# An attention kernel in which the causal mask is added as the first matmul of its accumulation group

### Which function is being tuned?

```python
cq = rms_norm(hidden_states @ w_qa.T, q_a_ln_w)
q = (cq @ w_qb.T).reshape(b, s, H, DQ).transpose(0, 2, 1, 3)
...
scores = jnp.einsum('bhqd,bhkd->bhqk', q_full, k_full) * scale
causal = jnp.triu(jnp.ones((s, s), dtype=bool), k=1)
scores = jnp.where(causal, -jnp.inf, scores)
attn = jax.nn.softmax(scores.astype(jnp.float32), axis=-1)
out = jnp.einsum('bhqk,bhkd->bhqd', attn, v)
...
x = x + layernorm(attention(layernorm(x)))      # then experts, a gated scan, a quantized FFN
```

### Which lines change?

In a diagonal chunk the mask matmul is issued first, with the flag that opens the accumulation group, and the three score matmuls follow without that flag. Chunks without a mask are as before. The planner's line is not touched: heads of four chunks have transposing steps after chunk one and after the last, in both kernels.

```diff
-                            pe.matmul(o, q_hi, lT_hi[:, 2, ks], start=True, stop=False)
-                            pe.matmul(o, q_hi, lT_lo[:, 2, ks], start=False, stop=False)
-                            if c == tile_at(p) // 4:
-                                pe.matmul(pS[at % 4][:, (n - 1) * P:n * P], identb[:], maskb[:], start=False, stop=False,
+                            diagonal = c == tile_at(p) // 4
+                            if diagonal:
+                                pe.matmul(pS[at % 4][:, (n - 1) * P:n * P], identb[:], maskb[:], start=True, stop=False,
                                           skip_group_check=True)
-                            pe.matmul(o, q_lo, lT_hi[:, 2, ks], start=False, stop=True).then_inc(sem("scored"), 1)
+                            pe.matmul(o, q_hi, lT_hi[:, 2, ks], start=not diagonal, stop=False, skip_group_check=diagonal)
+                            pe.matmul(o, q_hi, lT_lo[:, 2, ks], start=False, stop=False, skip_group_check=diagonal)
+                            pe.matmul(o, q_lo, lT_hi[:, 2, ks], start=False, stop=True, skip_group_check=diagonal).then_inc(sem("scored"), 1)
```

### What did one profiled run look like?

One profiled execution on the slowest core, in us unless ns is written; L12 is line 12 of the kernel. 1 busy time (PEld: TensorE's weight loads), 2 busy tenths in 40 slices (PEclk: granted clock), 3 DMA queues, 4 the chain that ended last, 5 costly groups with the idle time before them and its releaser, 6 DMA issues. The chain is left out here.

```text
span 1732.5 us, 38201 instructions
## 1 busy us (share of the span) xinstructions
PE 1568.3 (91%) x14452; PEld 1322.7 (76%) x14452; DVE 1207.4 (70%) x2600; ACT 1021.0 (59%) x2017; POOL 301.2 (17%) x743
## 2 busy tenths in 40 slices
PE   3679999999899999999999999999938999988997
PEld 1357787788788778888888888888836878866886
DVE  3847776777777677778777878787855547566564
ACT  2336665666576566667667667667624355555573
POOL 3511111211111211211121121121010012020231
PEclk9879999999999999999999999999978999999999
DMA  8000000000000000000000000000012200000000
GB/s 240 1 0 2 2 1 2 2 2 2 2 1 2 2 1 2 2 2 2 2 2 2 2 2 2 2 2 2 2 40 65 57 1 1 1 28 13 1 25 25
DMA packets 27814, 23.54 MB, mean 14 GB/s; under 512 B 9692, under 2 KB 25180, under 8 KB 27508
## 3 DMA queue, kind: packets, MB, share of 16 engines
q1 hardware_dynamic: 22324, 14.77, 3.1%
q10 hardware_dynamic: 5312, 6.33, 1.2%
HBM read 19.00 MB, written 2.10 MB: 12 GB/s over the span
## 5 line engine op out<-in xcount | busy, mean ns | idle before, releaser
L697 ACT ACTIVATE pT_hi<-pT 128x512 f16<-128x512 f32 (+3 forms) x640 | 341.2, 533 | 304.5 <-PE pT L615 303.0
L818 DVE TENSOR_TENSOR pT_lo<-pT,pT_hi 128x512 f16<-128x512 f32 (+3 forms) x640 | 387.4, 607 | 149.0 <-ACT pT_hi L697 141.9
L686 ACT ACTIVATE pr<-pS,nmx 128x512 f32<-128x512 f32 (+3 forms) x640 | 400.4, 626 | 26.1 <-DVE nmx L809 24.6
L806 DVE TENSOR_REDUCE cmx<-pS 128x1 f32<-128x512 f32 x576 | 338.7, 616 | 65.3 <-PE pS L602 59.9
L615 PE MATMUL pT<-ident,pr 128*128 128x128 f32 x2176 | 347.8, 276 | 16.4 <-DVE pT_lo L818 14.8
L615 PEld LDWEIGHTS pT<-ident,pr 128*128 128x128 f32 x2176 | 252.3, 140 | 48.6 <-ACT pr L686 24.7
L657 PE MATMUL pO<-c_hi,pT_hi 128*128 128x65 f16 x2176 | 265.6, 194 | 18.4 <-DVE O L836 17.7
L597 PE MATMUL pS<-lT_hi,qT_hi 128*128 128x512 f32 (+2 forms) x640 | 265.8, 415 | 3.0 <-ACT pr L686 3.0
L658 PE MATMUL pO<-c_lo,pT_hi 128*128 128x65 f16 x2176 | 266.4, 193 | 0.0
L659 PE MATMUL pO<-c_hi,pT_lo 128*128 128x65 f16 x2176 | 263.7, 192 | 0.0
L602 PE MATMUL pS<-lT_hi,qT_lo 128*128 128x512 f32 (+2 forms) x640 | 256.3, 400 | 0.0
(11 more groups left out here) (243 smaller groups left out, 2507.3 us busy)
## 6 DMA issues: line engine op xcount, KB each, us to landing
X<-in_x SPq DMA_DIRECT2D x4, 512.0 KB, 6.9
wo<-in_w_o ACTq DMA_DIRECT2D x1, 2048.0 KB, 14.1
out<-X SPq DMA_DIRECT2D x8, 256.0 KB, 2.0
raw<-in_wd SPq DMA_DIRECT2D x14, 128.0 KB, 2.1
raw<-in_wg SPq DMA_DIRECT2D x13, 128.0 KB, 2.8
raw<-in_wu SPq DMA_DIRECT2D x13, 128.0 KB, 2.7
wqn<-in_w_qn ACTq DMA_DIRECT2D x1, 1536.0 KB, 17.8
raw<-in_qg SPq DMA_DIRECT2D x6, 128.0 KB, 2.5
```

The lines of the kernel that those rows point to most:

```text
L686: act.activation(pr[:, at % RING, 0:n * P], pS[at % 4][:, 0:n * P], ACT.Exp, bias=nmx[:, p % 4:p % 4 + 1]).then_inc(sem("exped"), 1)
L697: act.activation(pT_hi[:, a % 4, 0:chunk[a][2] * P], src, ACT.Copy).then_inc(sem("t_hi"), 1)
L806: ch.inc(dve.tensor_reduce(cmx[:, p % 2, c:c + 1], pS[at % 4][:, 0:n * P], AX.X, ALU.max))
L818: dve.tensor_tensor(pT_lo[:, a % 4, 0:w], src, pT_hi[:, a % 4, 0:w], ALU.subtract).then_inc(sem("t_lo"), 1)
```

### What were the times without the change?

| what | us |
|---|---|
| median of three runs | 1733.1 |
| profiled execution | 1734.25 |
| its span, first to last instruction | 1732.5 |
| TensorE busy | 1568.3 (91%) |
| VectorE busy | 1207.4 (70%) |
| ScalarE busy | 1021.0 (59%) |
| GpSimd busy | 301.2 (17%) |
| attention loop | about 117 to 1246 |
| mean granted TensorE clock | 0.976 |

### What was predicted before the run?

TensorE was taken to bound the loop, with 32-bit weight loads open behind short 16-bit matmuls. 56 x 0.09 - 0.15 = 4.9 us off the median 1733.1 gave 1728.2, range 1725.4 to 1731.8.

### Faster or slower?

Run time stayed within half a per cent, down by 0.2%.

The changed kernel takes 1729.02 us (median of 16 runs, 1727.8 to 1730.55) against 1732.57 us of the kernel before on the same chip (16 runs, 1731.09 to 1735.1): 3.55 us less, a ratio of 0.998 with a 95% interval of 0.9973 to 0.9987. Forecast were 1728.2 and 4.9 us less. The direction held, the time lies in the range, and the gain is about a quarter smaller than the sum made it.

The account below looks back on a forecast made before the run.

Parts of the forecast that it names:

- What bounds the kernel, and the open load: TensorE's attention loop: a 32-bit weight load behind a short 16-bit matmul lies open by some 0.08 us.
- The seams: The 180 diagonals following scores or another fp32r matmul: no change, bounded by 1.8 us either way.
- The 15 two-chunk diagonals behind `turn`: Two-chunk heads with `turn` between their chunks: one open load fewer, 0.09 us saved at each.
- Rope: `turn` waits for GpSimd's rope in ten one-chunk groups, losing 20 diagonals' saving; three tile 3 groups lose 0.15 us in all.
- 20 diagonals: Two heads' diagonals in each of ten one-chunk groups where `turn` waits for rope: their saving counted as lost.
- No other wait eats it: TensorE's wait for O behind one-chunk groups hangs on its own scores, so the saving of 4.9 us goes through.
- Waited away: Rival, long groups' waits: one-chunk savings are lost, only 15 two-chunk diagonals count, 1.4 us saved, 1731.7; chance 0.12.
- The order does not matter: Rival, diagonal chunks: L602's 0.20 us belongs to the last matmul or q_lo, not its predecessor; 1733.1 us; chance 0.06.
- Slower at the seam: Rival, 180 seams: L597's load is held up and L602 keeps its 0.08; 14.4 us added, 1742.6; chance 0.06.
- Rope does not hold: Rival, ten one-chunk groups: `turn` could follow earlier, so 7.6 us come off, giving 1725.5; chance 0.04.

Follow-up runs that it names:

- e1: Kernel before, with the mask first only in the 58 diagonal chunks right behind a values step, third in the other 198: 1730.27 us against 1733.08.
- e3: Kernel before, with the mask second in all 256 diagonal chunks, between the two matmuls with q_hi: 1733.08 us against 1733.08.
- e10: Changed kernel with the mask matmul issued twice, both ahead of the score matmuls: 1739.59 us, ratio 1.0035 against the kernel before.
- e2: Kernel before, with the mask first only in the 198 diagonal chunks not behind a values step, third in the 58 others: 1732.25 us, ratio 0.9999.
- e6: Kernel before (mask third), with `turn` planned later in the 13 one-chunk groups without a `sum` step: 1732.53 us against 1732.69.
- e5: Changed kernel (mask first), with `turn` planned later in the 13 one-chunk groups without a `sum` step: 1725.52 us against 1732.69 of the kernel before.
- e4: Kernel before, with the mask matmul left out altogether, so another function: 1712.17 us, ratio 0.9873 against the kernel before.
- e9: Changed kernel with later `turn`, plus one transposing step behind each chunk in the second head of two-chunk groups: 1725.32 us against 1731.9 of the kernel before.

### Why was the prediction right, and where it was not?

*What bounds the kernel, and the open load.* Right. The long step went where the mask joined values matmuls: 0.59 to 0.49, a saving of 0.10 where 0.09 was taken and 0.06 to 0.10 was the span. e1 to e3 show that the predecessor decides and not the place in itself, and e10 that the mask's own time is not the difference. That it is the load is read from the rows.

*The seams.* Right: taken at nothing, bounded by 1.8. One step goes up as the other comes down, e2 and e3 do not differ from before, and three-chunk groups differ by 0.03 in the whole loop.

*The 15 two-chunk diagonals behind `turn`.* This step failed, and with it the three one-chunk diagonals behind `x_turn`, which are f32 transposes too (e2 has both kinds first and brings 0.10). I put the f32 transposes of `turn` among the short predecessors because L597's step behind them was 0.21, as behind values. A transpose takes 0.11 and covers the load; the same 0.21 was its own remainder. The term was 15 x 0.09 = 1.35 us; the chunks got 0.02 shorter each (0.595 to 0.576 in the median of eight), 15 x 0.02 = 0.3. They belonged with the seams. The difference between the forecast 4.9 and the 3.70 of the loop is 1.2, and this term's 1.05 is the largest part of it. The rest does not add up as neatly: the two-chunk groups brought 0.54 in all, of which 0.34 lie in two groups of tile 7 and not behind `turn`; and the four-chunk groups took 0.46 back. They grew by 0.39 in e6 too, where the mask is third, so no run ties that growth to the mask's place.

*Rope.* Right: the tile 0 groups got 0.18 us shorter (7.39 to 7.21), which is two heads and not four, and the last three of tile 3 0.32 to 0.34, where 0.31 was worked out (four heads at 0.09 less 0.05). The wait behind the second head grew by 0.13 rather than 0.18, since the first head brings less than the others. With the wait taken away (e5 against e6) 1.3 us more came out; the 1.8 that 20 diagonals should have brought lack what the first heads lose.

*No other wait eats it.* Right in the sum for one-chunk groups: 3.66 gained in them against 41 x 0.09 - 0.15 = 3.5, while the long groups grew by 0.49 in all, nearly all of it the 0.46 above. The wait for O is 17.8 us in 28 waits after the change, as before. Yet one wait was left out: the transposes of a group's first head come too early once its chunk is shorter. In ten of the sixteen groups the wait for rope hides that; with rope out of the way it took the 0.8 seen in e5. e4 shows that the step would not have held inside the long heads either, where 40% of a saving is waited away.

*The rivals.* "Waited away" would have left 1.4 us and fell. "The order does not matter" fell with e1 against e3. "Slower at the seam" fell with e2. "Rope does not hold" fell with e5 and e6.

### What carries over to other kernels?

Read TensorE's timeline by the distance between starts, and ask of each long matmul what covers its weight load. Here a short 16-bit matmul ahead of an fp32r one left 0.08 of its 0.11 us load in the open, so it paid to put the short matmuls together rather than between long ones. What such a place was worth depended on the neighbours, so count predecessors by kind before multiplying, and take as a predecessor's time the distance to a short successor, since the distance to a long one hides what it covers. A saving on the busiest engine reaches the end only where the next wait hangs on that engine's own work: here one wait (rope) held back a quarter of it (1.3 of 4.99) until the waiting step was planned later.

Of the kernels run, the changed kernel with the later `turn` (e5, 1725.52, and e9, 1725.32, not to be told apart) is faster than both kernels of the change.

### What did the runs show that was not expected?

- One 128-column 16-bit matmul between the same three others costs 0.03, 0.10 or 0.126 us by what stands ahead of it, though a second one beside it costs 0.054 to 0.060 in all three places.
- The start of an fp32r matmul is recorded 0.03 behind that of a transpose, though transposes follow one another at 0.11 and a 16-bit matmul behind the same transpose starts 0.11 after it. Read with e4's equal sums, the fp32r start is recorded before the transpose has given way. So the same 0.20 to 0.21 in the timeline meant an open load in one place and none in the other.
